# Third part of a graph network: 24 of 51 edge buckets gathered by row, expert weights taken from DRAM per tile

### What does this kernel compute?

```python
x = x + _L0_gnn_ref(_layernorm(x), ...)      # 16 relations, part one
x = x + _L0_ffn_ref(_layernorm(x)[None], ...)[0]   # chosen half of the nodes, part two
# third part
def _L1_gnn_ref(ego, edge_row, edge_col, edge_val, W1, b1, W2, b2):
    side = segment_sum(edge_val[:, None] * ego[edge_col], edge_row)
    sum_emb = leaky_relu((ego + side) @ W1.T + b1)
    bi_emb = leaky_relu(ego * side @ W2.T + b2)
    return bi_emb + sum_emb
def _L1_ffn_ref(x, Wg, bg, bias, W1, b1, W2, b2):   # 8 experts, 256 -> 512 -> 256, top 2
    topk_vals, topk_idx = top_k(x @ Wg + bg + bias, 2)
    combine = (one_hot(topk_idx, 8) * softmax(topk_vals)[..., None]).sum(axis=1)
    h = relu(einsum('td,edh->teh', x, W1) + b1)
    return einsum('ted,te->td', einsum('teh,ehd->ted', h, W2) + b2, combine)
x = x + _L1_gnn_ref(_layernorm(x), src, dst, edge_weight, ...)
x = x + _L1_ffn_ref(_layernorm(x)[None], ...)[0]
```

### What was edited?

24 of the 51 buckets get no edge matrix any more: GpSimd fetches, for each of their pairs, the other node's row from DRAM (`table1`) into `far_rows` by an indirect DMA of 128 rows of 1 KB, a step ahead, and TensorE multiplies these rows with one one-hot matrix (`far_to`). The 27 others are built as before, in 8 chunks instead of 14, with one-hots in 4 buffers instead of 2. Row numbers for all steps are worked out ahead of the first. The expert weights are no longer held in SBUF: SyncE loads those of a tile (0.5 MB each of the two layers) from DRAM, in place of VectorE's copies. The last steps of a node (count of picks, hand-over to the sorting, first part of its output, listing of tiles) move from the end of a step into the next one, and the expert tiles start one step later (86 instead of 88 of the 106 are within the steps).

```diff
-NCH = 2 * -(-BUCKETS // (2 * CHUNK))
-CHUNK_ENDS = [BUCKETS * c // NCH for c in range(NCH + 1)]
+NCH = 8
+GATHERED, FETCH = 24, 3
+CHUNK_ENDS = [GATHERED + (BUCKETS - GATHERED) * c // NCH for c in range(NCH + 1)]
 CHUNKS = [(a, b - a) for a, b in zip(CHUNK_ENDS, CHUNK_ENDS[1:])]
+ONEHOT_BUFS = 4
+AHEAD = ((3,), (4,), (), (5, 6), (7,), (8,), (9,), (10,))
...
-FIRST_NODE = 5
+FIRST_NODE = 6
...
             row_sp = sp.alloc_register("tile_row_sp")
+            expert_sp = sp.alloc_register("tile_expert_sp")
 
             def load_tile(j, q):
 
                 at_row = tile_register(sp, row_sp, 1, j, SPARE_ROW)
+                e = tile_register(sp, expert_sp, 0, j, EXPERTS - 1)
                 wait(sp, r_tr, j - 1)
-                wait(sp, r_w2, j - 1)
+                wait(sp, r_gate, j - 1)
                 sp.dma_start(tok[q], sorted_d[bass.ds(at_row, P), :]).then_inc(r_in[q], 16)
+                wait(sp, r_hid, j - 1)
+                sp.dma_start(wt1[q], ew1[bass.ds(e, 1), :, :].rearrange("e (k p) n -> p (e k) n", p=P)
+                             ).then_inc(r_wt1[q], 16)
+                wait(sp, r_y, j - 1)
+                sp.dma_start(wt2[q], ew2[bass.ds(e, 1), :, :].rearrange("e (c p) n -> p (e c) n", p=P)
+                             ).then_inc(r_wt2[q], 16)
+                hold(sp)
 
             def load_pair(node, pair):
 
-                sp.wait_ge(r_tiles, 2 * node)
+                sp.wait_ge(r_tiles, 2 * (node - 1))
                 hold(sp)
-                sp.wait_ge(r_out, 32 * node)
+                sp.wait_ge(r_out, 32 * (node - 1))
                 hold(sp)
                 load_tile(2 * pair, 0)
                 load_tile(2 * pair + 1, 1)
...
 
-                if t == 1:
-                    sp.wait_ge(s_tab, 16)
-                    sp.dma_start(ew1_sb, ew1.rearrange("e (k p) n -> p e k n", p=P)).then_inc(s_ew, 16)
-                    sp.dma_start(ew2_sb, ew2.rearrange("e (c p) n -> p e c n", p=P)).then_inc(s_ew, 16)
...
+            def fetch_rows(i, c):
+
+                m = NCH * i + c
+                if c % (NCH // 2) == 0:
+                    pool.wait_ge(x_idx, 2 * i + 1 + c // (NCH // 2))
+                wait(pool, x_sum, m - NCH + 1)
+                hold(pool)
+                for n in range(FETCH * c, FETCH * (c + 1)):
+                    pool.indirect_dma_start(far_rows[:, n, :], None, table1,
+                                            bass.IndirectOffsetOnAxis(ap=far_idx[:, n:n + 1], axis=0)
+                                            ).then_inc(x_rows[c // (NCH // 2)], 16)
+
             def step1(tile, node, pair):
-                if pair is not None:
-                    pool.wait_ge(r_first, 16 * node)
-                    add_result(2 * pair, 0)
-                if node is not None:
-                    sort_rows(node)
-                if pair is not None:
-                    add_result(2 * pair + 1, 1)
-
+                prev, prev_pair = earlier(node), earlier(pair)
+                more = tile is not None and not (isinstance(tile, int) and tile == BLOCKS - 1)
+                for c in range(NCH):
+                    if more:
+                        fetch_rows(tile + 1, c)
+                    if c == 0 and prev is not None:
+                        sort_rows(prev)
+                    if c == 1 and prev_pair is not None:
+                        add_result(2 * prev_pair + 1, 1)
+                    if c == 6 and pair is not None:
+                        pool.wait_ge(r_first, 16 * (node - 1))
+                        add_result(2 * pair, 0)
+
+            for c in range(NCH):
+                fetch_rows(0, c)
             all_steps1(pool, step1)
+            sort_rows(BLOCKS - 1)
+            add_result(IN_LOOP - 1, 1)
...
             def hand_over(b, pair):
 
+                dve.wait_ge(d1["ct"], b + 1)
+                wait(dve, r_slot, b)
+                dve.tensor_tensor(g8[:, 9, :], ps_g[:, 16:16 + EXPERTS], place_next[:, :], ALU.add
+                                  ).then_inc(r_step, 1)
+                dve.wait_ge(r_step, R_STEPS * b + 1)
+                dve.tensor_tensor(place_next[:, :], place_next[:, :], ps_g[:, 32:32 + EXPERTS], ALU.add
+                                  ).then_inc(r_step, 1)
+                dve.wait_ge(r_step, R_STEPS * b + 2)
+                dve.tensor_copy(cTs[:, :], ps_g[0:EXPERTS, P:2 * P]).then_inc(d1["cts"], 1)
                 for q, mask in enumerate((OH1, OH2)):
                     n = R_STEPS * b + 2 + 2 * q
                     dve.tensor_tensor(g8[:, 10, :], g8[:, 9, :], mask, ALU.mult).then_inc(r_step, 1)
@@ -1259,6 +1308,9 @@
 
                 if pair is not None:
                     take_result(2 * pair + 1, 1, LOOP_BANKS)
+
+            def first_part(b):
+
                 dve.wait_ge(d1["b2"], b + 1)
...
             def side_onehots(i, c):
 
                 b0, n = CHUNKS[c]
-                m = NCH * i + c
-                wait(dve, e_built, m - 1)
-                dve.tensor_tensor(side_dst[c % 2][:, 0:n, :], iota_w[:, :].unsqueeze(1).broadcast_to([P, n, P]),
+                m, buf = NCH * i + c, c % ONEHOT_BUFS
+                wait(dve, e_built, m + 1 - ONEHOT_BUFS)
+                dve.tensor_tensor(side_dst[buf][:, 0:n, :], iota_w[:, :].unsqueeze(1).broadcast_to([P, n, P]),
                                   pair[:, 0, b0:b0 + n].unsqueeze(2).broadcast_to([P, n, P]), ALU.is_equal)
                 for j in range(n):
-                    ins = dve.tensor_scalar(side_src[c % 2][:, j, :], iota_w[:, :], pair[:, 1, b0 + j:b0 + j + 1],
-                                            pair_w[:, b0 + j:b0 + j + 1], ALU.is_equal, ALU.mult)
+                    dve.tensor_scalar(side_src[buf][:, j, :], iota_w[:, :], pair[:, 1, b0 + j:b0 + j + 1],
+                                      pair_w[:, b0 + j:b0 + j + 1], ALU.is_equal, ALU.mult)
+                wait(dve, x_sum, m + 1 - ONEHOT_BUFS)
+                for j in range(FETCH):
+                    b = FETCH * c + j
+                    ins = dve.tensor_scalar(far_to[buf][:, j, :], iota_w[:, :], pair[:, 1, b:b + 1],
+                                            pair_w[:, b:b + 1], ALU.is_equal, ALU.mult)
                 ins.then_inc(e_oh, 1)
 
             def side_ahead(i, c):
 
                 more = not (isinstance(i, int) and i == BLOCKS - 1)
-                if c + 2 < NCH:
-                    side_onehots(i, c + 2)
+                if c < NCH:
+                    side_onehots(i, c)
                 elif more:
-                    if c + 2 == NCH:
+                    if c == NCH:
                         decode(i + 1)
-                    side_onehots(i + 1, c + 2 - NCH)
+                    side_onehots(i + 1, c - NCH)
+
+            def all_row_numbers():
+
+                then(dve.tensor_copy(far_lane, tab4[:, 0, 0:BLOCKS, 0:GATHERED]))
+                then(dve.tensor_scalar(far_lane, far_lane, P.bit_length() - 1, None, ALU.logical_shift_right))
+                then(dve.tensor_copy(far_all, far_lane))
+                then(dve.scalar_tensor_tensor(
+                    out=far_all, in0=block_base[:, 0:GATHERED].unsqueeze(1).broadcast_to([P, BLOCKS, GATHERED]),
+                    scalar=float(P // BUCKET_STRIDE), in1=far_all, op0=ALU.mult, op1=ALU.add))
+
+            def row_numbers(i, half):
+
+                n = GATHERED // 2
+                wait(dve, x_rows[half], 16 * n * i)
+                dve.tensor_copy(far_idx[:, n * half:n * (half + 1)],
+                                far_all[:, bass.ds(i, 1), n * half:n * (half + 1)].rearrange("p o b -> p (o b)")
+                                ).then_inc(x_idx, 1)
...
             def step1(tile, node, pair):
-                for e in range(EXPERTS):
+                prev, prev_pair = earlier(node), earlier(pair)
+                more = tile is not None and not (isinstance(tile, int) and tile == BLOCKS - 1)
+                for e in range(NCH):
+                    if e == 0 and prev is not None:
+                        hand_over(prev, prev_pair)
+                    if e == 1 and prev is not None:
+                        first_part(prev)
                     if node is not None:
                         node_work(node, e)
+                    if e == 2 and prev is not None:
+                        list_tiles(prev)
                     if tile is not None:
-                        for c in STEP_CHUNKS[e]:
+                        for c in AHEAD[e]:
                             side_ahead(tile, c)
-                    if node is not None:
+                    if more and e in (0, 4):
+                        row_numbers(tile + 1, e // 4)
+                    if pair is not None:
                         tile_work(node, pair, e)
-                if node is not None:
-                    hand_over(node, pair)
                 if tile is not None:
                     take_side(tile)
...
-            def first_weights(j, q):
+            def tile_bias(j, q):
 
```

(154 more changed lines are left out.)

97 lines of the change are left out of this document (40 added, 57 removed).

### What did one profiled run look like?

How to read it: one execution, slowest core, us unless ns; L and a number is a source line. 1 busy time by engine, 2 the same in 40 slices (tenths; PEclk the granted TensorE clock), 3 DMA queues, 4 the chain that set the end, 5 groups by cost and what they waited for, 6 DMA issues and landing times. The chain is left out here.

```text
span 5947.6 us, 108159 instructions
## 1 busy us (share of the span) xinstructions
PE 5176.9 (87%) x35472; PEld 4524.0 (76%) x35472; DVE 3763.1 (63%) x11836; ACT 1135.9 (19%) x2448; POOL 1936.5 (33%) x1847
## 2 busy tenths in 40 slices
PE   6888886999999999998993599999999999999975
PEld 2333336888888888888882589999999999999975
DVE  3222225676666666677664787777777777777772
ACT  1111110111111111111110122222222222222221
POOL 0000006777777777777760000111111111111012
PEclk9999997899888888899985799999999999999987
DMA  3333324333333333333333300111111111110112
GB/s 144 135 127 128 134 121 118 105 107 105 106 106 101 101 99 100 104 103 107 107 94 109 106 15 23 24 24 24 24 24 24 24 23 22 24 24 22 23 28 37
DMA packets 241903, 442.75 MB, mean 74 GB/s; under 512 B 81224, under 2 KB 177232, under 8 KB 235056
## 3 DMA queue, kind: packets, MB, share of 16 engines
q0 software_dynamic: 97968, 240.34, 15.4%
q1 hardware_dynamic: 122704, 86.00, 5.1%
q10 hardware_dynamic: 21168, 115.61, 4.9%
HBM read 279.88 MB, written 156.86 MB: 73 GB/s over the span
## 5 line engine op out<-in xcount | busy, mean ns | idle before, releaser
L600 POOL DMA_INDIRECT ring<-table,idx x1617 | 1657.6, 1025 | 1390.5 <-DVE idx L816 911.8
L1926 PE MATMUL ps_y<-ring,acc 128*128 128x128 f32 x9604 | 1236.6, 282 | 6.6 <-ACT ring L1619 6.6
L1926 PEld LDWEIGHTS ps_y<-ring,acc 128*128 128x128 f32 x9604 | 1177.7, 199 | 17.3 <-ACT ring L1619 14.8
L1748 PE MATMUL ps_seg<-onehot,ring 128*128 128x64 f32 x6468 | 878.4, 304 | 54.3 <-DMA ring<-table,idx 54.3
L1748 PEld LDWEIGHTS ps_seg<-onehot,ring 128*128 128x128 f32 x6468 | 874.9, 221 | 57.3 <-DMA ring<-table,idx 38.2
L1910 PE MATMUL ps_seg<-ring 128*128 128x128 f32 x4998 | 689.3, 281 | 239.1 <-DVE ring L1293 234.9
L1910 PEld LDWEIGHTS ps_seg<-ring 128*128 128x128 f32 x4998 | 625.8, 195 | 259.9 <-DVE ring L1293 150.3
L659 POOL DMA_INDIRECT out_x<-w_sb x106 | 168.7, 1592 | 1798.2 <-DVE w_sb L1390 1575.5
L1293 DVE TENSOR_SCALAR ring<-iota_w,pair,pair_w 128x128 f32<-128x128 f32 x2499 | 698.5, 341 | 0.0
L1619 ACT ACTIVATE ring<-ps_seg 128x512 f32<-128x512 f32 (+1 forms) x686 | 384.0, 560 | 1247.7 <-PE ps_seg L1910 1246.1
L1715 PE MATMUL ps_seg<-arena,hT 128*128 128x512 f32 x1176 | 540.6, 611 | 0.0
(11 more groups left out here) (310 smaller groups left out, 5721.0 us busy)
## 6 DMA issues: line engine op xcount, KB each, us to landing
table<-arena ACTq DMA_DIRECT2D x49, 2048.0 KB, 6.6
ring<-table,idx POOLq DMA_INDIRECT x1617
w_sb<-sorted_d SPq DMA_DIRECT2D x106, 132.5 KB, 2.1
arena<-in_ew SPq DMA_DIRECT2D x2, 4096.0 KB, 19.8
xa<-in_x SPq DMA_DIRECT2D x49, 128.0 KB, 5.2
xb<-in_x SPq DMA_DIRECT2D x49, 128.0 KB
base_d<-base ACTq DMA_DIRECT2D x49, 128.0 KB
w_sb<-base_d SPq DMA_DIRECT2D x7, 896.0 KB, 6.0
```

Source lines behind the costliest of these rows:

```text
L600: pool.indirect_dma_start(ring[:, s, t, :], None, table0, bass.IndirectOffsetOnAxis(ap=idx[:, s, t:t + 1], axis=0)).then_inc(l0["rows"][s] ...
L1748: ins = pe.matmul(ps_sum[s][:, k * WIN:(k + 1) * WIN], ring[:, s, t, k * P:(k + 1) * P], onehot[:, s, t, :], start=(t == 0), stop=(t == TG ...
L1926: ins = pe.matmul(ps_side[:, k * P:(k + 1) * P], rows, edge_sum[c % 2][:, j * P:(j + 1) * P], start=(b == 0 and k == 0), stop=(b == BUCKET ...
```

### What were the times without the change?

| | before |
|---|---|
| median of 3 runs | 5944.17 us (5941.24 to 5996.15) |
| the profiled execution's own time | 5949.7 us |
| its span | 5947.6 us |
| PE busy in the span | 5176.9 us (87%) |
| DVE busy | 3763.1 us (63%) |
| ACT busy | 1135.9 us (19%) |
| POOL busy | 1936.5 us (33%) |
| HBM read, written | 279.88 MB, 156.86 MB |
| PE, third part's 4500 to 5000 us | 470.53 us of 500 |
| POOL, the same stretch | 51.60 us of 500 |

### What did the forecast say?

The prediction took TensorE to bound the third part's steps: 49 steps at likeliest 8 us save 390, less 45 for exposed first gathers and tail, gives 345, so about 5600 us, range 5500 to 5720.

### Did it help?

The kernel now needs 3.9% less time.

| | before | changed |
|---|---|---|
| median | 5957.68 us (4 runs, 5941.24 to 5996.15) | 5703.0 us (4 runs, 5688.81 to 5741.3) |
| ratio to before, 95% interval | | 0.9609 [0.9572, 0.9647] |
| span of the profiled execution | 5947.6 us | 5687.0 us |
| step with expert tiles, mean of 35 | 50.54 us | 44.37 us |
| step without them, after the first (mean of 4 before, of 5 changed) | 42.69 us | 36.50 us |

A forecast was written before the change was run, and what follows sets the result against it.

The forecast's parts named there:

- TensorE sets the pace, 6.5 us of matmuls a step go: Third part's steps: TensorE, busy 470.5 of 500 us, bounds; removing building matmuls of 24 of 51 buckets saves 6.5 us each step.
- Most of the 2.8 us of idle time should go too, likeliest 8 us a step: Third part's steps: four one-hot buffers remove most TensorE idle time; with removed matmuls, 6.5 to 9.3 us saved, likeliest 8.
- the lower bound of 320: Low end of the saving forecast over 49 steps, 320 to 455 us, at 6.5 to 9.3 us each.
- The gathers fit on GpSimd below TensorE's time: Third part's steps: 24 added gathers take GpSimd an estimated 31 to 40 us a step, below TensorE's 41 to 43.
- The first gathers, ahead of the first step, are 15 us exposed: Before the steps: the first gathers are not hidden and cost about 15 us for a half.
- The tail, the expert tiles after the last step, costs 30 us more: After the steps: two more expert tiles and slower weights there cost about 30 us.
- 390 less 45, so 345: Whole kernel: likeliest saving of 390 us over 49 steps, less 45 us exposed, gives 345 us saved.

### Why was the prediction right about the direction and too high in size?

The forecast was 5600 us, 344 us below the old time, with a range of 5500 to 5720; measured are 5703.0 us, 254.7 below the median of the kernel before on the same chip, 3.9% [3.5%, 4.3%]. Faster was right; the saving came to about two thirds to three quarters of the forecast. The step that failed is the saving of a step: the removed matmuls and most of the old idle time were both counted as won, 8 us together, and 6.2 came. The second is the loop of expert tiles after the steps, priced at 30 us and measured at 90.6. That 5703.0 lies within the range is in part luck: about 30 of the 254.7 us do not come from stretches that the change touches, which became 224.9 us shorter, and 5957.68 less 224.9 would be 5733.

**The main cause of the gain.** The 48 steps became 308.8 us shorter; a step with expert tiles went from 50.54 to 44.37 us. The matmuls removed are the smaller part of these 6.2 us: taken out of the old kernel alone they brought 2.7 us a step; put back into the changed one they cost only 1.8. The larger part, 3.4 to 4.4 us, is TensorE's wait for VectorE's one-hots and the slow clock behind it, which went with the rest of the change. With all matmuls back the step was 46.14 us, TensorE busy 495.67 of 500 us at a granted clock of 1.00, where the old kernel, with the same matmuls, had 470.53 of 500 at 0.97. Of these 4.4 us 2.6 are idle time, 1.3 are the clock, and 0.5 stay open. VectorE was busy 38.8 us of a step in the old kernel and 32.6 in that one. One-hot buffers (four for two, with their schedule) account for 1.7 us: with the matmuls back and two buffers the step took 47.81 us. What the rest owes to the moved last steps of a node, to the weight copies that went, to the fewer destination one-hots and to 8 chunks instead of 14 was not taken apart, and stays open.

**Step by step.**

- *TensorE sets the pace, 6.5 us of matmuls a step go.* Incomplete. TensorE's busy share was no proof that it alone set the step: each step also held a wait for VectorE and slow matmuls behind it. The 6.5 us were counted at the mean of slow and fast matmuls, 0.27 us each; at a granted clock of 1.00 one takes 0.252 us (140.1 us for 1110 records, two to a matmul), so 24 make 6.1.
- *Most of the 2.8 us of idle time should go too, likeliest 8 us a step.* This step failed. TensorE's wait for one-hots of 2.7 us went, and a wait of 2.5 us for the normed rows took its place, because VectorE now lists tiles for 4.5 us between the norm's statistics and its application, and because TensorE, having less to do, arrives earlier (with the matmuls back that wait is 0.4 us). The clock still falls, after 35 of 37 such waits, against 26 of 32 before. The saving was 6.2 us a step, with tiles or without, 308.8 in all, below the lower bound of 320. Moving the listing behind the application took the wait away and the clock to 1.00, but two others of 1.3 and 1.1 us came, and the steps together got only 20.8 us shorter.
- *The gathers fit on GpSimd below TensorE's time.* Right: GpSimd was busy 322.87 of 500 us, 28.7 us a step, and the multiplications that use the rows have no idle time ahead of them between 4300 and 4800 us.
- *The first gathers, ahead of the first step, are 15 us exposed.* About right, but a gain was missed. The norm stage had two 4 MB weight loads in SyncE's queue; at that place ScalarE waited 33.2 us between two of the norm's square roots and waits 11.8 without them. These 21.4 us are more than what was added between the last square root and the first neighbour sum (50.7 us before, 65.4 now); the stretch is 6.7 us shorter.
- *The tail, the expert tiles after the last step, costs 30 us more.* Mis-sized by a factor of three: it costs 90.6. Two more tiles at 7.4 us are 15 of it. The cause of most of the rest is the order of one queue: SyncE issues a tile's second weights only when their buffer is free, and the next tile's rows, which are needed first, stand behind that. With the second weights issued after the next tile's rows and first weights, the tail took 217.0 us instead of 286.2 and the kernel 5654.33 us (ratio to before 0.9537). With the order left and the weight loads cut to a sixteenth it still took 262.5, so the 1 MB a tile is the smaller part. I had priced the transfer and not what the load waits for.

The sum: 308.8 and 6.7 gained, 90.6 given back, makes 224.9 us by the traces, against 390 less 45, so 345, forecast. The steps missed by 81 us and the tail by 61; the norm stage made up 22 of that.

### What carries over to other kernels?

TensorE, the bounding engine, was busy 94% of the time here and still held by another one. Before a bounding engine's removed work is counted as time saved, look for the wait that recurs each step, and ask who will be late once the engine arrives earlier. Count with a recurring wait the slow clock behind it, where the trace shows one. When a copy from SBUF becomes a load, ask for each issue in the queue what it waits for and which earlier-needed load stands behind it; the bytes may be hidden while the order is not.

### What did the runs show of the hardware?

Between 3700 and 5340 us the kernels of five traces have one or two waits of 1 us or more of TensorE in a step of 43 to 51 us. With waits of 3.8 us the granted clock fell to 0.50 each time, during the wait or right behind it (34 of 34, old kernel without 24 matmuls), with 2.7 us 26 times of 32 (old kernel), with 2.5 us 35 of 37 (changed kernel), with 1.9 us 4 of 34 (matmuls back, two buffers), and with waits of 1.0 to 1.3 us never (85 waits in two kernels). A fall made the step about 1.6 us longer: 50.86 for 49.24 in the old kernel, 44.4 to 44.7 for 43.0 in the changed one, 49.25 for 47.62 with the matmuls back and two buffers. So 24 matmuls added to a step of 44.4 us cost 1.8 us instead of the 6.1 they take: they fill the place of a wait, and the falls went with it.

A load of 132.5 KB that SyncE issued 1.5 to 1.7 us after one of 512 KB landed in 3.8 us (median of 20 in the changed kernel's tail). It landed in 2.1 us where it was issued ahead of the second weights, and also where the order was kept and the weight loads were 32 KB.
